# A decoder layer with a delta-rule scan: constants in three tables, and the last projections moved between the leading chunk steps

### Which function is being tuned?

```python
q = _short_conv(x @ Wq, conv_q)      # 8 heads of 128
k = _short_conv(x @ Wk, conv_k)      # 3 x 8 heads
v = _short_conv(x @ Wv, conv_v)      # 3 x 8 heads
beta = 2.0 * sigmoid(x @ Wb);  g = -exp(A_log) * softplus(x @ Wa + dt_bias)
q = _l2norm(q) * d ** (-0.5);  k = _l2norm(k)
def step(S, inp):                    # scanned over 256 tokens
    S = S * exp(gt)
    for i in range(3):
        kS = einsum('bhd,bhde->bhe', ki, S)
        S = S + bi * (ki * (vi - kS))
    return S, einsum('bhd,bhde->bhe', qt, S)
gate = x @ Wg
o = o * rsqrt(mean(o * o) + 1e-05) * rms_weight * silu(gate)
out = o @ Wo
```

### Which lines change?

- The small constants come as three tables in three transfers (two of them issued by ACT) in place of 24 transfers on one queue; the constant of ones is written by POOL. The first weights come in four quarters, and the first two banks of Q are computed before the small products for beta and decay, K1 before the decay products.
- V2 is taken out of the run of whole parts: three of its banks are computed in step -3 and one in step -2. V3 has three banks in step -2 and one in step -1. All four gate banks lie in step -1. On PE each bank stands between two products of the powers or the block corrections. DVE, ACT and POOL have their shares of the convolutions moved in the same way.
- The clearing of the state goes from DVE to POOL, the third chunk slot to whichever weight buffer is free in that row, and some PSUM banks change.

```diff
@@ -65,14 +65,26 @@
 
+FIRST_TABLE = (("conv_w", P, ((PARTS - 1) * H, CONV)), ("w_ab", P, (KC, 4 * H)))
+SMALL_TABLE = (("A_log", TOK, (H,)), ("dt_bias", TOK, (H,)), ("c_upto", TOK, (P,)), ("c_after", TOK, (L,)), ("c_spread", TOK, (NHH * L,)))
+LATER_TABLE = (
+    ("c_ident", P, (P,)), ("c_eye_b", L, (BLK,)), ("c_strict", L, (L,)), ("c_causal", L, (TOK,)),
+    ("theta", P, (FT,)), ("w_re", P, (FT,)), ("w_im", P, (FT,)), ("fb1", P, (FT,)), ("tw1", P, (3, 64)), ("rms_w", P, (1,)),
+    ("tb1", 64, (1,)), ("tw23", P, (P,)), ("tb2", P, (1,)), ("tb3", P, (1,)), ("xbq", P, (XG,)), ("xbk", P, (XG,)),
...
@@ -132,9 +151,8 @@
 
         at = [space, 0]
         KQ0, KQ1, SQ = lay([(H, P)] * 3, at)
-        spare = [w_part[1][:].rearrange("p k n -> p (k n)"), 0]
-        KQ2, X2 = lay([(H, P)] * 2, spare)
-        KQ = [KQ0, KQ1, KQ2]
+        third_slots = [lay([(H, P)] * 2, [w_part[b][:].rearrange("p k n -> p (k n)"), 0]) for b in range(BATCHES)]
+        KQ = [[KQ0, KQ1, kq] for kq, _ in third_slots]
         VT, = lay([(H, L)], at)
         DD, = lay([(H, P)], at, L)
         inv32, imr, rd32, rdt32, invT32 = lay([(H, BLK)] * 5, at, L)
...
@@ -283,8 +291,8 @@
 
         def weights(b, n):
             if n >= PARTS:
-                return 16 * (PARTS // 2) * BATCHES + 16
-            return 16 * (PARTS // 2) * b + 16 * (n // 2) + 16
+                return 16 * (PARTS // 2) * BATCHES + (0 if n == PARTS + 1 else 16)
+            return 16 * (PARTS // 2) * b + 16 * (n // 2) + (0 if (buffer(b, n)) == 0 else 16)
 
         def query_bank(b, q):
             return (bank[2 + q] if b == 0 else last_tail["bank"][2 + q])
...
@@ -295,7 +303,7 @@
 
 
         def place(n, q):
-            return (q + {0: 2, EARLY - 1: 1}.get(n, 0)) % BANKS
+            return (q + 2) % BANKS if n == 0 else q
 
 
         def tap_place(n, q):
@@ -309,9 +317,17 @@
         def proj_bank(b, n, q):
             if n == EARLY:
                 return GATE_BANKS[q]
-            if (n, q) == (EARLY - 1, 1):
-                return 1
-            return q if n in (NHH, NHH + 2) else 4 + q
+            if n > FIRST_V:
+                return V_BANKS[q]
+            return q if n == NHH else 4 + q
+
+
+        def buffer(b, n):
+            return (b + n) % 2
+
+
+        def norm_bank(q):
+            return bank[3] if q == 0 else bank[5]
 
 
...
@@ -347,33 +363,30 @@
                 sp.dma_start(out[bass.ds(b, 1)].rearrange("b (t p) d -> (b p) t d", p=P), tails[b]["x3"][:]).then_inc(s["stored"], 16)
 
             load_turned(0)
-            for dst, src in first_loads:
-                sp.dma_start(dst, src).then_inc(s["first"], 16)
-            load_weights(0)
-            load_weights(1)
-            for dst, src in loads:
-                sp.dma_start(dst, src).then_inc(s["const"], 16)
+            for q in (2, 3, 0, 1):
+                cols = slice(2 * DH * q, 2 * DH * q + 2 * DH)
+                sp.dma_start(w_part[0][:, :, cols], a["w_parts"][0][:, :, cols]).then_inc(s[f"w_quarter{q}"], 16)
+            load_weights(0, 1)
+            sp.dma_start(later_table[:], a["later_table"]).then_inc(s["const"], 16)
             for n in range(2, PARTS):
                 sp.wait_ge(s["proj_ps"], BANKS * (n - 1))
-                load_weights(n)
...
             load_context(0)
             for b in range(BATCHES - 1):
                 used = PARTS * BANKS * b
-                sp.wait_ge(s["proj_ps"], used + BANKS * (PARTS - 1))
-                load_weights(0)
-
                 sp.wait_ge(s["proj_ps"], used + BANKS * PARTS)
+                load_weights(b + 1, 0)
                 load_turned(b + 1)
                 sp.wait_ge(s["o_ps"], CH * b + CH - SLOTS + 1)
-                load_weights(1)
+                load_weights(b + 1, 1)
                 sp.wait_ge(s["ctxT_a"], b + 1)
                 load_context(b + 1)
                 for n in range(2, PARTS):
                     sp.wait_ge(s["proj_ps"], used + BANKS * (PARTS + n - 1))
...
@@ -502,10 +516,9 @@
                         pool.tensor_tensor(rstd[:], rs_in[:], minus_half[:], ALU.pow).then_inc(s["rstd_p"], 1)
 
                     if c == 1 - SLOTS:
+                        decays(b, q)
+                        part(b, EARLY - 2)
                         squares(b, q)
-                        decays(b, q)
-                        part(b, EARLY - 1)
-                        squares(b, q + 1)
                         rest(m)
                         first_power(q)
                         inverse_cast(m)
@@ -518,6 +531,9 @@
                         squares(b, q)
                     if stage:
                         decays(b, q)
+                    if c == -1:
+                        part(b, EARLY - 1)
+                        squares(b, q)
                     if back:
                         diagonal(n)
                     if state:
@@ -538,6 +554,10 @@
...
+                    pool.wait_ge(s["st_ps"], 2 * CH * b)
+                    for g in range(2):
+                        pool.memset(S[:, G * g:G * g + G, :], 0.0)
+                    pool.memset(R[0:TOK, :, L:P], 0.0).then_inc(s["clear_p"], 1)
 
                 for c in steps:
                     if c == -SLOTS:
...
@@ -810,32 +827,52 @@
 
                     if c == 1 - SLOTS:
                         power(0)
+                        part(b, EARLY - 2, banks=(3,))
                         stage_kq(b, q, (2, 3))
                         power(1)
-                        gate_out(b, 0)
+                        part(b, EARLY - 1, banks=(0,))
                         power(2)
-                        gate_out(b, 1)
+                        part(b, EARLY - 1, banks=(1,))
                         power(3)
-                        gate_out(b, 2)
-                        gate_out(b, 3)
-                        stage_kq(b, q + 1)
+                        part(b, EARLY - 1, banks=(2,))
                         blocks(q)
                         first_turned(q)
+                        return
+                    if c == -1:
+                        part(b, EARLY - 1, banks=(3,))
+                        power(0)
+                        stage_kq(b, q)
+                        gate_out(b, 0)
+                        power(1)
+                        gate_out(b, 1)
+                        outer_weights()
+                        power(2)
+                        outer_block(1, 2, 3, "r12_ps", "r12_a")
+                        outer_block(0, 1, 4, "r01_ps", "r01_a")
+                        gate_out(b, 2)
+                        power(3)
                         act.wait_ge(s["conv_v"], (PARTS - 1) * b + PARTS)
                         act.wait_ge(s["add_p"], ADDS * (PARTS - 1) * (b + 1))
                         stage_v(0)
+                        gate_out(b, 3)
+                        outer_block(0, 2, 3, "r02_ps", "rf_a")
+                        blocks(q)
+                        vn_out(0)
+                        vn_out(1)
...
@@ -1045,17 +1081,19 @@
                 sine(c, 2)
                 sine(c, 3)
 
+            part(0, 0, banks=(2, 3))
+            act.wait_ge(s["small"], 16)
+            A(neg_a[:], neg_a[:], ACT.Exp).then_inc(s["setup_a"], 1)
             start(0)
-            part(0, 0)
+            part(0, 0, banks=(0, 1))
+            part(0, 1)
             decays(0)
-            for n in range(1, FIRST_V):
+            for n in range(2, FIRST_V):
                 part(0, n)
             act.wait_ge(s["setup_v"], 6)
...
@@ -1092,15 +1131,22 @@
 
 
             def part(b, n, mid=None, banks=None):
-                e = n % 2
-                pe.wait_ge(s[f"w_in{e}"], weights(b, n))
+                e = buffer(b, n)
+                if (b, n) == (0, 0):
+                    pe.wait_ge(s["x_in"], 16)
+                else:
+                    pe.wait_ge(s[f"w_in{e}"], weights(b, n))
                 if n == 0 and not first(b):
                     pe.wait_ge(s["y_a"], 2 * CH * b)
                 if n == NHH:
                     pe.wait_ge(s["eseg_a"], 4 * b + 4)
                 order = banks or sorted(range(BANKS), key=lambda q: place(n, q))
                 for q in order:
-                    if n > 0 and n != NHH:
+                    if (b, n) == (0, 0):
+                        pe.wait_ge(s[f"w_quarter{q}"], 16)
+                    if (n, q) == (EARLY, BANKS - 1):
+                        pe.wait_ge(s["raw_a"], PARTS * BANKS * b + BANKS * EARLY + 1)
+                    elif n > 0 and n != NHH:
                         bank_free(b, *before(n, q))
                     for j in range(2):
                         o = DH * (2 * q + j)
@@ -1108,7 +1154,7 @@
                             ins = MM(bank[proj_bank(b, n, q)][:, T * j:T * j + T], w_part[e][:, k, o:o + DH], xT[:, k, :],
                                      start=(k == 0), stop=(k == KC - 1))
                     ins.then_inc(s["proj_ps"], 1)
-                    if mid and q == (0 if banks or n == EARLY - 1 else 1):
```

(162 more changed lines are left out.)

126 lines of the change are left out of this document (61 added, 65 removed).

### What does the profiler show before the change?

The page is one execution under the profiler, slowest core; times in us unless marked ns, Lnnn a source line. Parts: engine busy times, 40 slices in busy tenths (PEclk is TensorE's granted clock), DMA queues, the critical chain, the costliest instruction groups (busy, mean ns, idle before and its releaser), DMA issues.

```text
span 562.4 us, 19998 instructions; the slowest of 8 cores (553.8 to 562.4 us)
## 1 busy us (share of the span) xinstructions
PE 501.9 (89%) x8378; PEld 426.6 (76%) x8378; DVE 412.9 (73%) x1180; ACT 353.1 (63%) x957; POOL 268.2 (48%) x283
## 2 busy tenths in 40 slices
PE   2999986999999988989999769999999997888895
PEld 1788875888888877765888659888798875667774
DVE  2599997686877875285698766898788726798875
ACT  2668854675777755536588446776576547596842
POOL 2426867466775732062175775676775335000030
PEclk9999996698998999988899858999899999789999
DMA  6324591000000020024341000000000600000000
GB/s 181 104 76 151 193 244 69 3 3 4 5 3 3 3 79 9 1 74 125 117 152 76 2 3 3 4 4 3 3 5 4 226 2 1 1 1 0 1 20 19
DMA packets 9241, 27.82 MB, mean 49 GB/s; under 512 B 2764, under 2 KB 5440, under 8 KB 6720
## 3 DMA queue, kind: packets, MB, share of 16 engines
q1 hardware_dynamic: 9152, 26.54, 14.6%
HBM read 24.98 MB, written 1.55 MB: 47 GB/s over the span
## 4 chain that ended last, share of the span: by engine, by line
PE 61%; DVE 16%; ACT 11%; issue 6%; POOL 2%; DMA 1%; SPq 1%; POOLq 0%; DVEq 0%; ACTq 0%
PE bank L1108 13%; PE bank L1289 6%; PE bank L1199 5%; PE bank L1338 5%; PE bank L1298 5%; PE bank L1232 4%; DVE co L1741 4%; PE bank L1320 3%; PE bank L1330 2%; PE bank L1147 2%; ACT state_all L685 2%; PE bank L1311 2%; PE bank L1242 2%; PE bank L1182 2%; DMA w_part<-in_w_parts 1%
## 5 line engine op out<-in xcount | busy, mean ns | idle before, releaser
L1108 PE MATMUL bank<-xT,w_part 128*128 128x256 f32 x512 | 122.0, 399 | 5.1 <-DMA w_part<-in_w_parts 4.2
L1741 DVE SCALAR_TENSOR_TENSOR co<-bank,conv_w,co 128x253 f32<-128x253 f32 (+2 forms) x252 | 99.8, 471 | 27.5 <-ACT co L663 27.5
L1108 PEld LDWEIGHTS bank<-xT,w_part 128*128 128x128 f32 x512 | 101.3, 200 | 22.6 <-DMA w_part<-in_w_parts 4.3
L663 ACT ACTIVATE co<-bank,conv_w 128x256 f32<-128x256 f32 x112 | 45.8, 494 | 33.4 <-PE bank L1108 33.4
L756 ACT ACTIVATE desk<-bank 96x256 f16<-96x256 f32 x64 | 23.9, 373 | 67.2 <-PE bank L1232 67.2
L1826 DVE STREAM_TRANSPOSE desk<-desk 96x256 f16<-96x256 f16 x64 | 28.1, 439 | 28.3 <-ACT desk L756 28.2
L417 POOL TENSOR_TENSOR state_all<-state_all 128x512 f32<-128x512 f32 x14 | 17.8, 1271 | 60.6 <-ACT state_all L685 60.4
L1232 PE MATMUL bank<-desk 32*32 32x64 f16 (+1 forms) x1920 | 34.0, 188 | 12.1 <-DVE desk L1834 4.1
L1232 PEld LDWEIGHTS bank<-desk 32*32 32x32 f16 x1920 | 24.4, 94 | 24.0 <-issue 20.3
L490 POOL TENSOR_TENSOR r_and_v<-space,c_ones 32x256 f32<-32x256 f32 x48 | 34.6, 720 | 13.9 <-PE bank L1289 7.8
L502 POOL TENSOR_TENSOR rstd<-rs_in,minus_half 128x2 f32<-128x2 f32 x16 | 11.2, 701 | 55.2 <-DVE rs_in L1865 55.2
(11 more groups left out here) (310 smaller groups left out, 1283.1 us busy)
## 6 DMA issues: line engine op xcount, KB each, us to landing
w_part<-in_w_parts SPq DMA_DIRECT2D x18, 1024.0 KB, 5.7
w_o<-in_w_o SPq DMA_DIRECT2D x1, 1024.0 KB, 10.6
xT<-in_xT SPq DMA_DIRECT2D x2, 256.0 KB, 2.8
xwk<-in_xwk SPq DMA_DIRECT2D x1, 512.0 KB, 11.8
xwq<-in_xwq SPq DMA_DIRECT2D x1, 512.0 KB, 12.2
xwo<-in_xwo SPq DMA_DIRECT2D x1, 512.0 KB, 15.1
x_tok<-in_x SPq DMA_DIRECT2D x2, 256.0 KB, 11.0
kept<-space SPq DMA_DIRECT2D x1, 512.0 KB
```

The costliest lines, as they stand in the source:

```text
L663: ins = A(co[:, i, :], src[:, j, :], ACT.Copy, scale=conv_w[:, i, CONV - 1:CONV])
L1108: ins = MM(bank[proj_bank(b, n, q)][:, T * j:T * j + T], w_part[e][:, k, o:o + DH], xT[:, k, :], start=(k == 0), stop=(k == KC - 1))
L1741: v.scalar_tensor_tensor(o, src[:, j, 0:T - late_by], conv_w[:, tile, k:k + 1], o, ALU.mult, ALU.add).then_inc(s["tap_v"], 1)
```

### What were the times without the change?

| | |
|---|---|
| time, median of 2 runs | 568.8 us (568.66 to 568.93) |
| profiled execution | 564.25 us |
| its span, slowest core (4) | 562.4 us; the cores 553.8 to 562.4 us |
| PE busy | 501.9 us (89%) |
| DVE busy | 412.9 us (73%) |
| ACT busy | 353.1 us (63%) |
| POOL busy | 268.2 us (48%) |
| PE clock granted, mean of the core | 0.935 |

### What was predicted before the run?

With DVE and PE nearly full at the start and DVE the floor of the leading steps (38.8 of 49 us), the sum was 568.8 - 6 (start) - 10 (leading steps, both rows) = 553 us, range 545 to 562 us.

### What happened to the run time?

Slower: a run takes 6.5% more time than it did.

The changed kernel is slower: its time is 1.065 of that of the kernel before (95% interval 1.054 to 1.077), against a forecast of 553 us. The changed kernel's median is 609.4 us over 11 runs and that of the kernel before 575.7 us over 10. In some runs the cores of one die or of both show a lower clock and the time is longer; such runs stand in the medians and not in the ratios, and the last experiment, where five of six runs were such and the sixth had a low clock on both dies, has no ratio and is read from cores 0 to 3. The profiled execution of the changed kernel took 608.96 us (its page is of core 0, 607.2 us, mean granted clock 0.892).

A forecast was written before the change was run, and what follows sets the result against it.

The forecast's parts named there:

- The earlier first projection: At the kernel's start, the first projection begins near 6 us instead of 13.10; the lead is kept, gaining about 6 us.
- the small products only change their place: At the kernel's start, the beta products, 1.92 us, are moved and add no cost.
- PE's own work: In the leading steps, PE has work for some 32 us at full clock, the added banks included.
- The holes: Leading steps: five more banks in step -1 fill PE's idle time; 5 us a row, 10 us for both.
- DVE as the floor: Leading steps: DVE's 38.8 us of busy time in 49 us sets the floor, less about 1.5 us of clearing.
- POOL as the doubt: Step -1: POOL, busy 9.70 of 10 us from 90 to 100 us, also gets a tap sum and the squares.
- strongest other side: Step -1: clock stays low, added banks cost 3.46 us each, DVE and POOL run late; start gain lost, 569 us.

The follow-up runs named there:

- the last experiment: Changed kernel with taps of V2 and V3 over 16 columns on ACT, POOL and DVE and one of four products per gate bank; no ratio measured.

### Why was the prediction wrong?

The forecast was 553 us, and the kernel became 6.5% slower. The main cause of that is the interleaving of V2, V3 and the gate with the leading chunk steps: it makes the stretch between the first norms and the first product with the state 16.7 us longer in the first row (58.1 us in place of 41.4) and 14.7 us in the second (57.3 in place of 42.6). With all of the new start but the old steps the kernel takes 1.012 of the time before; the new steps bring it to 1.065. The rest is the new order of the start.

**The earlier first projection, right, and its gain, wrong in sign.** The prediction said that the first projection would start near 6 us, that the engines are nearly full afterwards, so that the lead is kept, and that this gives 6 us. The first projection does start at 6.96 us in place of 13.10. But the first norms come 7.7 us later than before. The step that failed is that the small products only change their place, at no cost, and with it that an earlier start is kept. The changed order has K1 where the decay products stood; K1 needs the banks of Q, and DVE frees them only after the small operations for beta and decay, which in the new order lie between its taps of Q (16.08 to 20.48 us). The decay products needed no such bank and had filled that gap. PE stands still for 5.22 us, K1 then takes 9.98 us where a whole part (16 products, 32 instructions) took 7.07 us in the second row before, and the decay products take 7.0 us in place of 4.7. DVE, which was busy 17.79 of 19 us where the parts ran before, so stands still for 9.21 us ahead of the taps of K2. With the small products, Q, the decay products and K1 back in the old order, and the new loads kept, the first norms come at 59.5 us, 13.1 us before those of the changed kernel, and the kernel takes 1.043 of the time before. That is 5.4 us before those of the kernel before: the early loads bring about what was forecast, and the order costs 13 us.

The windows of the changed kernel show the clock after that wait, and those of the kernel before the same times:

```profile
15.00:23.00 8.00, 2.78 (x14) 2.15 (x12) 7.16 (x16) 4.48 (x12) 6.32 (x5) 0.93 0.37 131
23.00:33.00 10.00, 10.00 (x33) 8.07 (x34) 9.28 (x32) 2.52 (x7) 1.19 (x1) 0.71 0.01 2
33.00:45.00 12.00, 12.00 (x32) 6.54 (x33) 2.76 (x9) 7.68 (x18) 3.88 (x4) 0.61 0.25 87
```

```profile
15.00:23.00 8.00, 8.00 (x32) 6.55 (x30) 2.43 (x6) 4.47 (x13) 1.52 (x2) 1.00 0.17 22
23.00:33.00 10.00, 10.00 (x46) 6.94 (x46) 9.32 (x31) 6.54 (x16) 3.38 (x4) 1.00 0.30 107
33.00:45.00 12.00, 12.00 (x57) 10.58 (x56) 11.17 (x30) 9.53 (x26) 4.26 (x5) 1.00 0.38 134
```

PE is busy for only 2.78 of 8 us, and the granted clock of the next 22 us is 0.71 and 0.61, where the kernel before has 1.00 throughout. So the wait of 5.22 us cost more than its own length. The Trainium skill, "TensorE: Matmul & The Clock Gate", "HAM oscillation — how this bites in real kernels", describes waits between bursts of products after which the next burst runs at half clock; these rows agree in kind.

**The work ahead of the norms was free.** The prediction counted what the banks would fill where they go, and not what they leave. The changed kernel has five banks less before the first norms, at 1.8 us each (7.07 us for four) some 9 us of PE. The norms come no earlier for it: at 72.6 us with the new steps and at 72.5 us with the old ones, both behind the new start. PE now waits 7.6 us there for POOL's squares, and they wait for the last taps of V1 and the keys on ACT. In the kernel before POOL had done these squares at 64.34 us, and PE came from its banks to the norms at 65.62 us, so that the banks cost 1.3 us there at most. They lay in a wait and cost next to nothing, and taking them out of it gained nothing.

**PE's own work, counted too low.** The prediction put the work of PE in the leading steps at some 32 us at full clock, the five banks included, and so took DVE with 38.8 us for the fuller engine. The windows of the kernel before that it used, each busy time times its clock, add up to 17.29 + 6.44 + 3.50 + 6.31 = 33.5 us without the five banks, and at 1.99 us a bank to some 43 us with them (an estimate; part of the first window lies ahead of the norms, where banks leave). For the stretch alone the same estimate gives 35.05 x 0.76 = 26.6 us before and 45.26 x 0.82 = 37.1 us in the changed kernel, more than DVE's 34.20 us. There was less room to fill than the prediction took.

**The holes are not filled, and the order of the other engines' queues is what counts.** The prediction expected five more banks in step -1 to fill the holes of PE and bring 5 us a row. This is its main failure: step -1 became some 6 us longer, and step -2, for which it had no term, 10 to 12 us. The chain of waits of the changed kernel, core 4 (start, length, engine, tile, line), shows one turn of it in each of two steps:

```profile
86.72 0.47 ACT co L685
87.19 2.19 ACT state_all L702 x6
89.44 1.27 POOL state_all L431
90.71 1.23 POOL co L432
92.20 1.22 POOL co L435
93.42 1.86 POOL space L442
95.28 0.25 issue
95.53 0.97 PE bank L1231 x45
96.76 0.54 PE bank L1281 x17
97.30 3.49 PE bank L1154 x8
...
110.82 0.47 ACT co L685
111.28 2.19 ACT state_all L702 x6
...
117.52 1.86 POOL space L442
119.51 0.65 PE bank L1231 x44
```

A bank of V2 or V3 is copied out by ACT (L685), ACT makes POOL's taps (L702), POOL adds them (L431 to L435), and only then squares the next chunk (L442), on which PE's norms wait (L1231); the next power (L1281) stands behind the norms in PE's list though its input has long been there. The Trainium skill, "PSUM — Partial Sum Buffer", "Engine vs sequencer instructions", says that the queues of ScalarE, VectorE and GpSimdE are strictly first in, first out, and that products start in program order; this chain agrees. Before, POOL squared first, and step -2 came from its first power to its norms in 3.7 us (77.03 to 80.75 us) where it now takes 11.7 us (83.84 to 95.53 us).

Narrowing the taps of V2 and V3 to 16 columns on ACT and POOL takes 7.2 and 6.4 us from the two stretches and brings the ratio to 1.037. Putting the squares and the keys ahead of V2's taps in step -2 takes 3.7 and 3.0 us. So somewhat under half of the added 15 to 17 us a row comes from these shares of ACT and POOL, and about half of that can be had by their order in step -2 alone.

**DVE as the floor, wrong.** The prediction took DVE's busy time for the floor of the stretch. With DVE's busy time there cut from 34.20 to 25.49 us, under 1 us a row was gained beyond what ACT and POOL had given (ratio 1.039 against 1.037).

**POOL as the doubt, half right and not priced.** The prediction named POOL's tap sum and squares in step -1 as the doubt. The engine is right and the place only in part: PE waits 1.19 us for the squares in step -1 and 4.33 us in step -2. The strongest other side was a time of 569 us by banks at half clock that make DVE and POOL late. The banks in steps -2 and -1 did take 3.5 us and 2.0 us by turns, and what they made late was the chain. Leaving out twelve gate products a row changed nothing (ratio 1.065 both times). But what the way to 569 us left out is larger: the order of the queues in step -2, and the start.

**What stays open.** With the taps narrowed on all engines each stretch is still 7 to 9 us longer than before. On core 4 step -2 is 3.8 us longer (19.8 against 16.0 us, first power to first power), with two banks more on PE, and step -1 6.7 us (25.6 against 18.9 us, 2.0 us of it a stop of PE without a wait that the profile shows). In step -1 the values, the keys and the first products with the state now stand after the last power, since V3 ends late: from the last power to the next step's first it takes 7.4 us where it took 4.4 us. The strongest candidate for the rest is PE's own added banks: with the taps narrowed on ACT and POOL alone, PE is busy for 20.03 of 22.00 us in step -1 (core 4, 102.1 to 124.1 us). No run settles that, since the runs without the gate's products lowered the clock as well. These shares were read from the traces and not isolated.

### What carries over to other kernels?

Before filler work is moved into a latency chain, look at what ends the wait where it comes from: if the engine would wait there anyway, the filler is free and moving it gains nothing. Filler for one engine brings shares for the others; put each share behind the work on which the chain waits in that engine's queue, since a queue that runs in order holds up the chain while the filler is in front. Expect less from it than the wait was long (here some 3 us a row), as the next wait comes to light. And a run that leaves work out of PE is no clean test of whether that work was hidden while the granted clock moves with it: read the clock beside the time. An earlier start is worth only what survives to the next fixed meeting point, so read the moments (first norms, first use of the state) and not the first instruction.

### What did the hardware show beyond that?

Leaving work out of PE in a stretch with waits bought no time, and the granted clock fell with it. With twelve gate products a row left out, the clock of the second row's stretch was 0.72 to 0.74 on all eight cores in place of 0.82 or 0.83. In the first row, core 4, it was 0.72 in place of 0.82, PE's busy time fell only from 45.26 to 44.05 us, and a group of eight dot products that took 1.11 us in step -1 of the changed kernel took 2.02 us. With the taps narrowed as well the clock of the first row's stretch was 0.74 to 0.77 with the gate cut and 0.85 to 0.91 without, in stretches of much the same length (51.10 us on core 0, 51.30 us on core 4).

PE can stop inside a run of equal products while the profile shows nothing that it waits for. It did so once on four cores with the new start on the old steps (4.8 to 7.7 us) and on three cores with the squares ahead of V2's taps (3.3 to 6.8 us), always in the first row, and on no core of the kernel before or of the changed one for over 2 us. The cause stays open; where it falls on the slowest core it is in the time.
